# Expert results scattered by slot to (token, pick) rows, and loaded plainly in the output stage

**Profiler page.** One profiled execution on the slowest core, in us unless ns is written; L12 is line 12 of the kernel. 1 busy time (PEld: TensorE's weight loads), 2 busy tenths in 40 slices (PEclk: granted clock), 3 DMA queues, 4 the chain that ended last, 5 costly groups with the idle time before them and its releaser, 6 DMA issues. The chain is left out here.

```text
span 5935.8 us, 66184 instructions
## 1 busy us (share of the span) xinstructions
PE 4887.2 (82%) x20680; PEld 2750.9 (46%) x20680; DVE 2403.7 (40%) x4770; ACT 1514.8 (26%) x3688; POOL 3466.3 (58%) x3393
## 2 busy tenths in 40 slices
PE   8999999420599997989778978468888888888888
PEld 5555658410355554445444544234444444444444
DVE  0002225897122222222222222355665556656654
ACT  2233335360133332333223323101111111111111
POOL 0000000006777777777777777477777777777773
PEclk9999999755799998999889989779999989999999
DMA  8887879972343433333233322333333322222310
GB/s 168 184 182 194 196 183 237 280 271 70 110 117 117 119 113 95 88 97 93 83 85 90 94 84 67 124 94 103 105 110 99 117 84 86 85 86 86 106 58 34
DMA packets 840396, 711.25 MB, mean 120 GB/s; under 512 B 596072, under 2 KB 681710, under 8 KB 836090
## 3 DMA queue, kind: packets, MB, share of 16 engines
q1 hardware_dynamic: 666362, 466.30, 28.8%
q0 software_dynamic: 109312, 139.69, 8.9%
q10 hardware_dynamic: 64512, 102.79, 5.0%
HBM read 440.11 MB, written 385.75 MB: 139 GB/s over the span
## 5 line engine op out<-in xcount | busy, mean ns | idle before, releaser
L1106 POOL DMA_INDIRECT y_ring<-ye,slots x1568 | 1578.0, 1006 | 477.7 <-issue 475.8
L435 POOL DMA_INDIRECT xe<-chunk,slots x1568 | 1541.4, 983 | 477.0 <-issue 477.0
L1139 PE MATMUL cp<-padded,taps_o 128*128 128x448 f32 x4032 | 1639.6, 564 | 62.5 <-DVE padded L1327 62.5
L1139 PEld LDWEIGHTS cp<-padded,taps_o 128*128 128x128 f32 x4032 | 786.8, 199 | 819.2 <-issue 785.0
L923 ACT ACTIVATE hid<-hid_ps,b_cols 128x448 f32<-128x448 f32 x1120 | 710.2, 634 | 1487.2 <-PE hid_ps L877 1389.8
L885 PE MATMUL y_ps<-hid,w_sb 128*128 128x448 f32 x2240 | 938.3, 564 | 0.4 <-DVE yt L948 0.4
L877 PE MATMUL hid_ps<-xt,w_sb 128*128 128x448 f32 x2240 | 890.0, 540 | 1.5 <-DVE xt L942 1.5
L515 POOL MEMSET zeros<- 98x512 f32 x1 | 0.5, 526 | 1110.0 <-POOLq L107 1110.0
L1205 ACT ACTIVATE outb<-cp,shift,s 128x448 f32<-128x448 f32 x224 | 162.3, 725 | 1746.3 <-PE cp L1139 1746.2
L885 PEld LDWEIGHTS y_ps<-hid,w_sb 128*128 128x128 f32 x2240 | 425.1, 200 | 338.6 <-issue 338.0
L1282 DVE SCALAR_TENSOR_TENSOR logits<-y_ring,gates,logits 128x128 f32<-128x128 f32 x1568 | 432.5, 346 | 332.4 <-DMA y_ring<-ye,slots 315.6
(11 more groups left out here) (195 smaller groups left out, 3627.7 us busy)
## 6 DMA issues: line engine op xcount, KB each, us to landing
xe<-zeros SPq DMA_DIRECT2D x16, 3920.0 KB
rows_in<-xe SPq DMA_DIRECT2D x280, 224.0 KB, 2.7
ye<-rows_out SPq DMA_DIRECT2D x280, 224.0 KB, 2.3
xin<-in_x_dram SPq DMA_DIRECT2D x256, 196.0 KB
conv<-rows ACTq DMA_DIRECT2D x256, 196.0 KB
pix<-conv SPq DMA_DIRECT2D x224, 224.0 KB, 5.1
xn<-hat SPq DMA_DIRECT2D x112, 448.0 KB, 4.4
chunk<-xn POOLq DMA_DIRECT2D x112, 448.0 KB, 3.9
```

The lines of the kernel that those rows point to most:

```text
L435: pool.indirect_dma_start(out=self.xe[:, :], out_offset=bass.IndirectOffsetOnAxis(ap=self.slots[:, c, n * CHK + j:n * CHK + j + 1], axis=0 ...
L1106: pool.indirect_dma_start(out=y[ch][c][:, j * C:(j + 1) * C], out_offset=None, in_=ye[:, :], in_offset=bass.IndirectOffsetOnAxis(ap=slots[ ...
L1139: last = pe.matmul(cp[i % 2][:, 0:HB * W], taps[:, t, :], padded[b][:, img, hb * HB + kh:hb * HB + kh + HB, kw:kw + W], start=(t == 0), st ...
```

**Timings so far.**

| what | value |
|---|---|
| median of 3 runs | 5935.22 us (5931.2 to 5939.27) |
| the profiled execution: its time, its span | 5937.62 us, 5935.8 us |
| TensorE (PE) busy | 4887.2 us, 82% |
| GpSimd (POOL) busy | 3466.3 us, 58% |
| VectorE (DVE) busy | 2403.7 us, 40% |
| ScalarE (ACT) busy | 1514.8 us, 26% |
| moved by DMA | 711.25 MB, mean 120 GB/s |
| chain that ended last, by engine | POOL 26%, issue 8%, PE 2% |
| chain, by line | POOL y_ring L1106 26%, PE cp L1139 2% |
| scatter to `xe`, L435, 1568 instructions | 1541.4 us busy, 983 ns each, 477.0 us of issue before them |

**Reference program.**

```python
T = N * H * W                                   # 100352 tokens
logits = xf @ Wg + bg
topv, topi = jax.lax.top_k(logits, 2)
wts = jax.nn.softmax(topv, axis=-1)
order = jnp.argsort(-wts[:, 0])
cap = int(1.25 * T / 8)                         # 15680 slots for each expert
...
keep = pos < cap                                # pos: place among the picks of the expert, by priority
slot = jnp.where(keep, tiF * cap + pos, E * cap)
buf = jnp.zeros((E * cap + 1, C)).at[slot].set(xrep)
h = gelu(einsum('ecd,edf->ecf', buf[:-1].reshape(E, cap, C), W1) + b1[:, None, :])
y = einsum('ecf,efd->ecd', h, W2) + b2[:, None, :]
gate = jnp.where(keep, wo.reshape(-1), 0.0)
moe = (yf[slot] * gate[:, None]).reshape(T, 2, C).sum(axis=1)     # back in token order
x = input + x_skip + layer_scale * moe
...                                             # layer 1
a = h_swish(bn(w1 @ pooled)); out = x * sigmoid(ww @ a_w) * sigmoid(wh @ a_h)
out = conv3x3(out) ; out = bn(out); out = out * sigmoid(out)
```

**Change tried.** A row of `xe` becomes 130 floats wide: it carries the number of its token's (token, pick) row and the token's first expert; empty slots carry 1e9. The expert stage copies that number to its result row, plus T where the expert is not the token's first. `ye` has rows of 129 floats. A new table `yt` has a row for each (token, pick), zeroed by 128 plain DMAs between the tiles of the expert stage. GpSimd walks over the results by slot, in 18 rounds of up to 896 slots for each of the 8 experts: it loads a group, turns the carried numbers into an index and scatters its rows to `yt`. Round 0 is in the expert stage, after the last chunk; the other 17 are in the output stage. The output stage loads both picks of a chunk from `yt` with one plain DMA, once a count of finished rounds is reached, which routing worked out for each chunk. The output stage has two output buffers in place of four.

```diff
+ROW = C + 2
+YROW = C + 1
+NOWHERE = 1.0e9
+GROUP = 7 * 128
+FILL_ROUNDS = 16
...
 class Scatter:
+    def number(self, pool, n):
+        ...
+        pool.tensor_scalar(self.chunk[i][:, :, C], self.ids[:, ch * CHK:(ch + 1) * CHK], float(g * 128 * KT), None, ALU.add)
+        pool.tensor_scalar(self.chunk[i][:, :, C + 1], self.first_expert[:, n * CHK:(n + 1) * CHK], 0.0, None, ALU.add
+                           ).then_inc(self.numbered, 1)
...
     def put(self, pool, n, limit):
         pool.wait_ge(self.chunk_in[i], (turn + 1) * 16)
+        if n + 1 < self.chunks:
+            self.number(pool, n + 1)
+        pool.wait_ge(self.numbered, n + 2)
...
+class Results:
+    RING = 3
+    ...
+    def landed(self, pool, q):
+        i = q % self.RING
+        pool.wait_ge(self.result_out[i], 16 * sum(self.shape(h)[1] for h in range(i, q + 1, self.RING)))
+        if q % E == E - 1:
+            pool.sem_inc(self.rounds_out, 1)
+
+    def put(self, pool, q, limit, q_end):
+        p, k = self.shape(q)
+        if q >= 2:
+            self.landed(pool, q - 2)
+        pool.memset(self.rows[(q + 1) % self.RING][:], 0.0).then_inc(self.cleared, 1)
+        pool.wait_ge(self.cleared, q + 1)
+        if q + 1 < q_end:
+            self.load(pool, q + 1)
+        pool.wait_ge(self.index_here, q + 1)
+        for j in range(k):
+            pool.indirect_dma_start(
+                out=self.yt[:, :],
+                out_offset=bass.IndirectOffsetOnAxis(ap=self.index[q % self.RING][0:p, j:j + 1], axis=0),
+                in_=self.rows[q % self.RING][0:p, j, 0:C], in_offset=None,
+                bounds_check=limit, oob_is_err=False).then_inc(self.result_out[q % self.RING], 16)
+        if q + 1 < q_end:
+            self.turn_index(pool, q + 1)
...
 def route_phase(...):
                     kept = runs["kept"][:, :, 1:GR]
                     do(dve.tensor_tensor(kept, kept, spare[:].unsqueeze(2).to_broadcast([128, E, GR - 1]), ALU.add))
+                    fold(most[:, 0:GR - 1], kept, ALU.max, first, GR - 1)
+                    do(dve.memset(rounds_needed[:], 1.0))
+                    do(dve.memset(most[:, GR - 1:GR], float(CAP)))
+                    for r in range(1, s["ROUNDS"]):
+                        do(dve.scalar_tensor_tensor(rounds_needed[:], most[:], float(r * GROUP), rounds_needed[:],
+                                                    ALU.is_gt, ALU.add))
+                    do(dve.tensor_copy(needed_out_rounds[:], rounds_needed[:]))
...
 def expert_phase(...):
             scatter.landed(pool, PR * NCHK - 1)
+            for e in range(E):
+                pool.wait_ge(tile_out[e], 2 * 16)
+            results.load(pool, 0)
+            results.turn_index(pool, 0)
+            pool.wait_ge(filled, 16 * E * FILL_ROUNDS)
+            for q in range(E):
+                results.put(pool, q, last_row, E)
...
-                    sp.wait_ge(turned, t - RING + 1)
+                    sp.wait_ge(out_ready, t - RING + 1)
...
+            def fill(e, q):
+                at = q * s["FIRST"] + e * per_turn
+                sp.dma_start(y_tok[bass.ds(at, per_turn), :].rearrange("(p a r) c -> p a (r c)", p=FP, r=4),
+                             zeros[:].unsqueeze(1).to_broadcast([FP, per_turn // (4 * FP), 4 * C])).then_inc(filled, 16)
...
-                dve.tensor_copy(rows_out[e % RING][0:TM, :, :], back_ps[0:TM, :, :]).then_inc(out_ready, 1)
+                dve.tensor_scalar(second[0:TM, :], rows_in[e % RING][0:TM, :, C + 1], float(e), float(s["T"]),
+                                  ALU.not_equal, ALU.mult).then_inc(second_set, 1)
+                dve.wait_ge(second_set, t + 1)
+                dve.tensor_tensor(rows_out[e % RING][0:TM, :, C], rows_in[e % RING][0:TM, :, C], second[0:TM, :], ALU.add)
+                dve.tensor_copy(rows_out[e % RING][0:TM, :, 0:C], back_ps[0:TM, :, :]).then_inc(out_ready, 1)
...
 def output_phase(...):
-    OUTS = 4
+    OUTS = 2
...
+            def load_y(g, ch, first):
+                if not first:
+                    sp.wait_ge(z_ready, (g - 1) * NCHK + ch + 1)
+                elif ch == NCHK - 1:
+                    sp.wait_ge(const_turned, 10)
+                sp.wait_ge(results.rounds_out, sp.value_load(needed[0:1, bass.ds(g * NCHK + ch, 1)], min_val=1,
+                                                             max_val=s["ROUNDS"]))
+                sp.dma_start(y_pair[ch], yt_v[bass.ds(g, 1), :, :, ch * CC:(ch + 1) * CC].rearrange("g p c d -> (g p) c d")
+                             ).then_inc(y_in[ch], 16)
...
-            for g in range(PR):
-                pair(g, g == 0)
+            results.load(pool, E)
+            results.turn_index(pool, E)
+            for q in range(E, results.groups):
+                results.put(pool, q, last_row, results.groups)
+            for q in range(results.groups - 2, results.groups):
+                results.landed(pool, q)
```

More of the change, by code:

```diff
@@ L41, in plan @@
     assert tm * tiles * BLOCKS == cap and tm <= 128
-    return dict(N=n_images, T=tokens, CAP=cap, PR=pairs, J=pairs * KT, TM=tm, TILES=tiles, DROP=E * cap)
+    rounds = -(-cap // GROUP)
+    first_row = E * CHK * 2 * 14 * 8
+    assert first_row * FILL_ROUNDS == 2 * tokens
+    return dict(ROUNDS=rounds, FIRST=first_row, N=n_images, T=tokens, CAP=cap, PR=pairs, J=pairs * KT, TM=tm, TILES=tiles, DROP=E * cap)
 class Steps:
@@ L142, in conv_norm_phase @@
         std_ready, rstd_ready, hat_ready = sem("std_ready"), sem("rstd_ready"), sem("hat_ready")
-        logits_scaled, logits_done = sem("logits_scaled"), sem("logits_done")
+        logits_scaled = sem("logits_scaled")
         xn_out = [sem(f"xn_out{q}") for q in range(SETS)]
@@ L408, in __init__ @@
         self.chunks = s["PR"] * NCHK
-        self.chunk = [sb(f"chunk{i}", [128, CHK * C]) for i in range(self.RING)]
+        self.tokens = s["T"]
+        self.chunk = [sb(f"chunk{i}", [128, CHK, ROW]) for i in range(self.RING)]
+        self.ids = sb("ids", [128, KT])
+        self.first_expert = sb("first_expert", [128, s["J"]], BF16)
+        self.numbered = sem("numbered")
+        self.first_row = s["FIRST"]
         self.chunk_in = [sem(f"chunk_in{i}") for i in range(self.RING)]
@@ L412, in __init__ @@
         self.chunks_scattered = sem("chunks_scattered")
+    def number(self, pool, n):
+        g, ch = divmod(n, NCHK)
+        i = n % self.RING
+        pool.tensor_scalar(self.chunk[i][:, :, C], self.ids[:, ch * CHK:(ch + 1) * CHK], float(g * 128 * KT), None, ALU.add)
+        pool.tensor_scalar(self.chunk[i][:, :, C + 1], self.first_expert[:, n * CHK:(n + 1) * CHK], 0.0, None, ALU.add
+                           ).then_inc(self.numbered, 1)
     def load(self, pool, n):
@@ L417, in load @@
         i = n % self.RING
-        pool.dma_start(self.chunk[i][:], self.xn[g * 128:(g + 1) * 128, ch * CHK * C:(ch + 1) * CHK * C]
-                       ).then_inc(self.chunk_in[i], 16)
+        pool.dma_start(self.chunk[i][:, :, 0:C], self.xn[g * 128:(g + 1) * 128, ch * CHK * C:(ch + 1) * CHK * C]
+                       .rearrange("p (j c) -> p j c", j=CHK)).then_inc(self.chunk_in[i], 16)
     def landed(self, pool, n):
@@ L437, in put @@
                     out_offset=bass.IndirectOffsetOnAxis(ap=self.slots[:, c, n * CHK + j:n * CHK + j + 1], axis=0),
-                    in_=self.chunk[i][:, j * C:(j + 1) * C], in_offset=None,
+                    in_=self.chunk[i][:, j, :], in_offset=None,
                     bounds_check=limit, oob_is_err=False).then_inc(self.scattered[i], 16)
@@ L441, in put, with __init__, shape, load @@
             self.landed(pool, n - 1)
-def route_phase(nc, s, logits, xe, slots, gates, needed, scatter):
+class Results:
+    RING = 3
+    def __init__(self, nc, ctx, s, ye, yt):
+        sb = lambda name, shape, dt=F32: ctx.enter_context(nc.sbuf_tensor(name, shape, dt))
+        sem = lambda name: ctx.enter_context(nc.semaphore(name))
+        self.ye, self.yt, self.cap, self.groups = ye, yt, s["CAP"], s["ROUNDS"] * E
+        self.last = s["FIRST"] + 2 * s["T"] - 1
+        self.rows = [sb(f"result{i}", [128, CHK, YROW]) for i in range(self.RING)]
+        self.index = [sb(f"result_index{i}", [128, CHK], U32) for i in range(self.RING)]
+        self.rows_here = [sem(f"rows_here{i}") for i in range(self.RING)]
+        self.index_here = sem("index_here")
+        self.result_out = [sem(f"result_out{i}") for i in range(self.RING)]
+        self.rounds_out = sem("rounds_out")
+        self.cleared = sem("result_cleared")
+    def shape(self, q):
+        r, e = divmod(q, E)
+        left = self.cap - r * GROUP
+        return (128, CHK) if left >= GROUP else (left // BLOCKS, BLOCKS)
+    def load(self, pool, q):
+        r, e = divmod(q, E)
+        p, k = self.shape(q)
+        at = e * self.cap + r * GROUP
+        pool.dma_start(self.rows[q % self.RING][0:p, 0:k, :], self.ye[at:at + p * k, :].rearrange("(p k) c -> p k c", k=k)
+                       ).then_inc(self.rows_here[q % self.RING], 16)
```

(98 more changed lines are left out.)

**After the run.** New time over old: 1.2015, so slower.

The changed kernel takes 7128.87 us (median of 8, 7122.38 to 7136.5), against 5932.53 us before: a ratio of 1.2015, 95% interval 1.2002 to 1.2029. The profiled execution has a span of 7131.2 us, 1195.4 us more than the 5935.8 us of before.

The account below looks back on a forecast made before the run. GpSimd's rounds were to hold the output stage with TensorE idle, then TensorE to bind: expert stage to 3790 us, 1232 us of rounds, 1900 us of output, about 6900 us; 8 in 10 between 6450 and 7150.

Parts of the forecast that it names:

- Empty slots stand in front: Before the output stage's first load: 40,700 empty slots, 13,000 taken for the emptiest expert, so 15 rounds, 14 with TensorE idle, 1232 us.
- The price of a round: GpSimd's scatters: 11 us for a group of seven, 88 us for a round of eight experts.
- The output stage without gathers: Output stage with results always in time: TensorE binds, about 1900 us, 200 us less than before.
- the price of a pair: Output stage: 115 us of TensorE for each of 16 pairs of images, from about 113 us read in the profile.
- The expert stage: Expert stage with the first round in it: ends at 3790 us, its scatter running almost to its end at about 3770 us.
- The sum: Whole kernel: expert stage to 3790 us, 1232 us of rounds, 1900 us of output, about 6900 us.
- the scale with rounds: Rounds before the first output load set the time: 6570 us with 11, about 7190 us with all 18.
- the other side: If the experts are nearly full, one round suffices: 3790 + 1900 = 5690 us; faster by over 0.2% got 0.08.

**Why the prediction was right, and where it was off.**

**The main cause.** The kernel became 1196 us slower because the output stage stands still until GpSimd has put 17 of 18 rounds of results: its first load waited 1406.8 us, with TensorE idle from about 3890 to 5340 us. With all scatters kept and only that wait removed (other rows read, of the same size) the kernel took 5748.7 us, 3.2% under the 5932.5 us of before. With every wait kept and the same 144 groups put in the order in which the tokens need them it took 5831.5 us, 1.8% under it. TensorE's wait for the summed tokens goes with the times: 1423 us in the changed kernel, 61 us with the groups in the order of need, 35 us with the wait removed. So neither the number of scatters nor their traffic beside the output stage is at fault, but the order of the groups, and the count that follows it, against the order of the loads.

**Empty slots stand in front.** The forecast read from the bytes of the gathers that only 42% of the picks are kept, so that 40,700 slots are empty, and took 13,000 for the emptiest expert, 15 rounds. The reading was right: the reference's routing of this input leaves 40,302 slots empty. The 13,000 was a guess between 5,800 and the 15,680 slots of an expert, and it was low: the first load needed round 17, so the emptiest expert's first rows reach beyond slot 14,336 (16 x 896); by the reference it has 15,102 empty slots. So 16 rounds stood in the output stage and not 14. They took 1405 us against the 1232 forecast; another 48 us, for which the forecast had no term, went by between the last store of the expert stage (3881.7 us) and the first scatter of the second round (3929.6 us).

**The price of a round.** Forecast 88 us. The 16 rounds of the output stage took 87.8 us each: for each of 8 experts 7 scatters 1.28 us apart, a memset of 0.87 us, a load and an index.

**The output stage without gathers.** Forecast about 1900 us, TensorE-bound, as 16 pairs of 115 us and 60 us of start and end; measured 1794 us after the wait, with TensorE busy 1684.8 us, 105 us a pair, and 109 us not busy. So the price of a pair was too high. A part of that is a misreading: 1622.64 us for 206 of the stage's 224 banks, 14 to a pair, are 110 us a pair, and not the 113 us that the forecast gives. Another part is that the old stage ran slower: the matmuls of its convolution averaged 565 ns at a granted clock of 0.92, and in the changed kernel, between 5500 and 7000 us, 549 ns at 0.98. TensorE's clock has two levels here, 1.2 and 2.4 GHz (0.50 and 1.00 in the trace): it stood at 0.50 all through the idle stretch, and averaged 0.92 between 3900 and 5800 us of the old kernel, where TensorE waited for summed tokens 32 times, 223.9 us in all.

**The expert stage.** Forecast 20 us longer, measured 106 us. The forecast had GpSimd's scatter run almost to the end of this stage, but put nothing on it for what the change adds there, 1 us on each of 104 chunks; the scatter paces the stage, so the end moved with it. With only the pause after each chunk cut by 1.00 us, the kernel took 7025.3 us, 103.6 us less than the changed kernel, and the stage's scatter ended at 3713.5 us, where it had ended at 3711.0 us before the change and at 3814.7 us with it. Of that 1 us, 0.6 us are two small operations and 0.44 us the load, which now lands in pieces of 512 B in place of 3584 B. The Trainium skill ("DMA: Bandwidth & Descriptors", section "SWDGE vs HWDGE vs iDMA") says that for DMAs issued from GpSimd a core's software computes each descriptor; the trace agrees as far as it goes: the same bytes cost GpSimd 599 ns in 128 pieces and 1037 ns in 896.

**The sum.** 3790 + 1232 + 1900 = about 6900 us was forecast; measured 3882 + 1455 + 1794 = 7131 us. Two terms were too small by 92 and 223 us, one too large by 106 us, so a part of the misses cancelled. The result lies 21 us under the upper end of the range, and that it lies inside owes something to luck.

**What failed: the scale with rounds, and the other side.** The forecast let the time fall by 88 us with each round that the first load does not wait for, 6570 us with 11, and 5690 us if the experts were full and one round sufficed. With the groups turned so that the first load needs one round, the kernel took 6580.9 us; with half of that turn, nine rounds, 6583.7 us. The step that failed is that only the first load's count was looked at. The count is a maximum over experts, and one full expert reaches its last group with the tokens of the first six pairs: chunk 42 of 112 needs all 18 rounds, and the ten pairs after it were loaded no earlier than 5397 us with the whole turn and 5402 us with half, however early the first one started. So even full experts would have needed their rows spread evenly over the tokens; that is worked out from these counts and was not run. Why this expert fills so early follows from the reference's routing of this input: 41,382 of its picks belong to tokens whose best weight is exactly 1 in float32, more than its 15,680 slots. All its slots go to such tokens, and among equals the earlier one wins; the routing puts slot 15,232 into chunk 42, where the trace has the wait for the last round.

**What to carry to other kernels.**

When a stage is fed by a producer that walks in another order, compare for every consumer step how much of the walk must be done, not only for the first step or in sum: here 984 scatters in place of 1568 gathers lost 20%, and the same 984 in the consumer's order won 1.8%. A count taken as a maximum over unequal parts follows the worst part twice, the emptiest at the start and the one that fills first after it. And bytes really moved against bytes that could be moved, in one DMA row, tell how full such a table is before anything is built.

**What the runs showed of the hardware.**

An indirect DMA of 128 rows cost GpSimd about 1 us whether its rows were written or not. With the groups in the order of need, the 238 scatters between 5020 and 5400 us belong to empty groups: GpSimd's queue moved 15.86 MB in that time, which the 34 plain loads of 451.5 KB account for (15.7 MB), and each scatter took 1008 ns; between 4100 and 4900 us, with groups that hold rows, the queue moved 65.83 MB, about twice its loads, and a scatter took 996 ns. The groups of the first stretch, then of the second (busy us, mean ns, idle before):

```profile
L531 POOL DMA_INDIRECT yt<-result,result_index x238 | 239.9, 1008 | 75.1 <-issue 75.1
```

```profile
L531 POOL DMA_INDIRECT yt<-result,result_index x502 | 500.0, 996 | 161.1 <-issue 161.1
```

And the scatters' writes beside the output stage's reads cost next to nothing: with the wait removed the stage moved 206 to 223 GB/s at a DMA share of 0.59 to 0.63, and its 16 pairs took 1804 us, from the first load at 3944.5 us to the end at 5748.3 us, against 1794 us in the changed kernel, where GpSimd was at rest for all but the first 55 us. TensorE was busy 1685.2 us of the one and 1684.8 us of the other.
